# Graph network, adjacency stage: a block row's sums kept in SBUF and stored once, loads and one-hot stores issued by SyncE

### What is the reference?

```python
def _L1_gnn_ref(x, edge_index):            # 5 steps; a loop at each node is added to the edges
    w = dinv[row] * dinv[col]
    m = jax.ops.segment_sum(w[:, None] * h[row], col, num_segments=n)
    h = (1.0 - ALPHA) * m + ALPHA * x
...
def _L2_gnn_ref(feat, edge_weight, src, dst):   # 10 steps
    msg = f[src] * edge_weight[:, None]
    agg = jax.ops.segment_sum(msg, dst, num_segments=n)
    f = (1.0 - ALPHA) * agg + ALPHA * feat_0
```

### What does the change do?

`acc` becomes two halves of one block row each (25 blocks by 128, both kinds of sum). VectorE adds each tile in place into the column of its block; it loads four numbers a group (`row_at`) into registers to find the columns, and the first of them also holds the number of block rows that must have been stored. GpSimd clears `acc` at the start, waits for the last group of a block row, stores the row as one transfer of 3.2 MB and then releases the half. SyncE no longer stores tiles; it issues the loads of the records and the stores of the one-hots, which ScalarE issued before. The slots go from four to six, the PSUM buffers of the sums from two to three, and ScalarE's stages move one or two groups ahead. In the tables the list `entry` gives way to `row_at`.

```diff
@@ -47,7 +47,7 @@
 BIG = 2.0 ** 100
 DW = 98
 SW3 = 49
-SPARE = 4 * G
+KEEP = 64
 T2 = -(-(E // P + NB) // (6 * G)) * (6 * G)
 NG2 = T2 // G
 WHERE = G
@@ -629,24 +629,21 @@
 def tile_tables(nc, mem):
 
 
-    for name, shape, dt in (("where", [1, NG * WHERE], I32), ("spot", [1, T2], I32), ("goes_on", [P, NG], F32),
+    for name, shape, dt in (("where", [1, NG * WHERE], I32), ("row_at", [1, NG * G], I32), ("spot", [1, T2], I32), ("goes_on", [P, NG], F32),
                             ("fresh", [P, NG], F32), ("last", [1, NB], I32)):
         mem[name] = nc.alloc_sbuf_tensor("m_" + name, shape, dt)
     with ExitStack() as ctx:
         def sb(name, shape, dt=F32):
             return ctx.enter_context(nc.sbuf_tensor(name, shape, dt))
 
-        is_last = sb("is_last", [1, T])
-        spare = sb("spare", [1, T])
-        real = sb("real", [1, T])
-        entry = sb("entry", [1, T])
+        odd = sb("odd", [1, T])
+        odd_i = sb("odd_i", [1, T], I32)
         dblk = sb("dblk_t", [1, T])
         sblk = sb("sblk_c", [1, T])
         sums_at = sb("sums_at", [1, T2])
         bank = sb("bank", [1, T2])
         upto = sb("upto", [1, NB, NG])
         groups = sb("groups", [1, NB])
-        s_iota = ctx.enter_context(nc.semaphore("s_iota"))
         s_tab = ctx.enter_context(nc.semaphore("s_tab"))
         pair = mem["pair"][0:1, :]
         where = mem["where"][:].rearrange("o (g k) -> o g k", k=WHERE)
@@ -655,12 +652,6 @@
             return row[:].rearrange("o (g j) -> o g j", j=G)
 
         with nc.Block() as block:
-            @block.gpsimd
-            def _(pool):
-
-                nc.gpsimd.iota(spare[:], [[0, T // SPARE], [1, SPARE]], base=NB * ROW, channel_multiplier=0,
-                               allow_small_or_imprecise_dtypes=True).then_inc(s_iota, 1)
-
             @block.vector
             def _(dve):
                 v = nc.vector
@@ -668,7 +659,6 @@
                 ch.note(v.memset(mem["keep"][:, 0:1], 0.0))
                 ch.note(v.tensor_tensor(mem["keep"][:, 1:T], mem["pair"][:, 1:T], mem["pair"][:, 0:T - 1],
                                         ALU.is_equal))
-                ch.note(v.memset(is_last[:], 0.0))
 
 
                 sblk_g = mem["sblk_t"][:].rearrange("p (g j) -> p g j", j=G)[:, :, 0]
@@ -679,19 +669,17 @@
                                         mem["iota"][0:1, 0:NB].unsqueeze(2).to_broadcast([1, NB, NG]), ALU.is_le))
                 ch.step(v.tensor_reduce(groups[:], upto[:], X, ALU.add))
                 ch.step(v.tensor_scalar(mem["last"][:], groups[:], 1.0, None, ALU.subtract))
+                ch.note(v.tensor_copy(odd_i[:], mem["sblk_t"][0:1, :]))
+                ch.step(v.scalar_tensor_tensor(dblk[:], mem["sblk_t"][0:1, :], -float(NB), pair, ALU.mult, ALU.add))
+
+                ch.note(v.tensor_scalar(sblk[:], mem["sblk_t"][0:1, :], 1.0, float(KEEP), ALU.max, ALU.mult))
+                ch.step(v.tensor_scalar(odd_i[:], odd_i[:], 1, None, ALU.bitwise_and))
+                ch.step(v.tensor_copy(odd[:], odd_i[:]))
+                row_at = mem["row_at"][:].rearrange("o (g j) -> o g j", j=G)
+                ch.step(v.scalar_tensor_tensor(odd[:], odd[:], float(NB), dblk[:], ALU.mult, ALU.add))
+                ch.note(v.tensor_copy(row_at[:, :, 1:G], by_group(odd)[:, :, 1:G]))
+                ch.step(v.tensor_tensor(row_at[:, :, 0], by_group(odd)[:, :, 0], by_group(sblk)[:, :, 0], ALU.add))
                 ch.step(v.tensor_scalar(sblk[:], mem["sblk_t"][0:1, :], float(NB - 1), None, ALU.min))
-                ch.step(v.tensor_tensor(is_last[:, 0:T - 1], pair[:, 1:T], pair[:, 0:T - 1], ALU.not_equal))
-                ch.step(v.scalar_tensor_tensor(real[:], pair, float(PAIRS), is_last[:], ALU.is_lt, ALU.mult))
-                dve.wait_ge(s_iota, 1)
-
-                ch.step(v.scalar_tensor_tensor(entry[:], sblk[:], float(ROW - NB), pair, ALU.mult, ALU.add))
-                ch.step(v.tensor_tensor(entry[:], entry[:], spare[:], ALU.subtract))
-                ch.step(v.tensor_tensor(entry[:], entry[:], real[:], ALU.mult))
-                ch.step(v.tensor_tensor(entry[:], entry[:], spare[:], ALU.add))
-                ch.step(v.tensor_copy(mem["entry"][:], entry[:]))
-                ch.step(v.scalar_tensor_tensor(dblk[:], mem["sblk_t"][0:1, :], -float(NB), pair, ALU.mult, ALU.add))
-
-
                 ch.step(v.tensor_scalar(where[:, :, 1:G], by_group(dblk)[:, :, 1:G], float(DW), None, ALU.mult))
                 ch.step(v.tensor_scalar(sblk[:], sblk[:], float(SW3), None, ALU.mult))
                 ch.step(v.scalar_tensor_tensor(where[:, :, 0], by_group(dblk)[:, :, 0], float(DW * FIRST),
@@ -709,7 +697,8 @@
 def adjacency(nc, mem):
 
 
-    SLOTS = 4
+    SLOTS = 6
+    SUMS = 3
     with ExitStack() as ctx:
         room = Room(nc, ctx, "a_")
         rec = room.sb("rec", [P, SLOTS, G, META])
@@ -717,79 +706,80 @@
         hs_wide = room.sb("hs_wide", [P, 2, G, P])
         hd_weighted = room.sb("hd_weighted", [P, 2, G, P])
         turned = room.sb("turned", [P, SLOTS, G, HOT, P], BF16)
-        acc = room.sb("acc", [P, SLOTS * G, 2 * P])
+        acc = room.sb("acc", [P, 2, 2 * NB, P])
         ptr = [room.ps(f"ptr{b}", [P, G, 2, P], BF16) for b in range(2)]
-        sums = [room.ps(f"sums{b}", [P, G, 2 * P]) for b in range(2)]
-        s_rec, s_oht, s_out = ([room.sem(f"{name}{b}") for b in range(SLOTS)] for name in ("s_rec", "s_oht", "s_out"))
+        sums = [room.ps(f"sums{b}", [P, G, 2 * P]) for b in range(SUMS)]
+        s_rec, s_oht = ([room.sem(f"{name}{b}") for b in range(SLOTS)] for name in ("s_rec", "s_oht"))
         s_second = room.sem("s_second")
         s_weighted = room.sem("s_weighted")
-        s_hs, s_wide, s_hot, s_ptr, s_sums, s_turned, s_acc, s_init = (
-            room.sem(n) for n in ("s_hs", "s_wide", "s_hot", "s_ptr", "s_sums", "s_turned", "s_acc", "s_init"))
-
-        def store(engine, tiles):
-
-            def stage(n, b, first):
-                _, at = nc.values_load_multi_w_load_instructions(
-                    mem["entry"][0:1, bass.ds(n * G + tiles[0], len(tiles))], engines=[engine.engine], min_val=0,
-                    max_val=NB * ROW + SPARE - 1,
-                    skip_runtime_bounds_check_because="tile_tables takes them from pairs and spare places")
-                for k, j in enumerate(tiles):
-                    engine.wait_ge(s_acc, n * G + (j + 1))
-                    place = mem["ADJ"][bass.ds(at[k], ROW)].rearrange("(p h d) c -> p h d c", p=P, h=2)
-                    engine.dma_start(place[:, :, 0], acc[:, b * G + j].rearrange("p (h c) -> p h c", h=2)
-                                     ).then_inc(s_out[b], 16)
-            return stage
+        s_hs, s_wide, s_hot, s_ptr, s_sums, s_turned, s_acc = (
+            room.sem(n) for n in ("s_hs", "s_wide", "s_hot", "s_ptr", "s_sums", "s_turned", "s_acc"))
+        s_zero, s_row, s_kept, s_due = (room.sem(n) for n in ("s_zero", "s_row", "s_kept", "s_due"))
 
         with nc.Block() as block:
             @block.gpsimd
             def _(pool):
 
+                nc.gpsimd.memset(acc[:].rearrange("p h k c -> p (h k c)"), 0.0).then_inc(s_zero, 1)
                 nc.gpsimd.dma_start(mem["META"], mem["meta"][:]).then_inc(s_second, 16)
                 nc.gpsimd.dma_start(mem["PLACE2"], mem["place2"][:]).then_inc(s_second, 16)
+                pool.wait_ge(s_zero, 1)
+                pool.sem_inc(s_kept, 1)
+                whole = mem["ADJ"].rearrange("(s p h d) c -> s p h d c", s=NB, p=P, h=2)
+                for s in range(NB):
+                    _, last = nc.values_load_multi_w_load_instructions(
+                        mem["last"][0:1, s:s + 1], engines=[pool.engine], min_val=0, max_val=NG - 1,
+                        skip_runtime_bounds_check_because="tile_tables counts the groups of a block")
+                    group = pool.snap(last[0] & 511).with_bounds(min_val=0, max_val=NG - 1)
+                    pool.wait_ge(s_acc, group * G + G)
+                    pool.sem_inc(s_due, 1)
+                    nc.gpsimd.dma_start(whole[s], acc[:, :, (s % 2) * NB:(s % 2 + 1) * NB]).then_inc(s_row, 16)
+                    pool.wait_ge(s_row, 16 * (s + 1))
+                    pool.sem_inc(s_kept, 1)
                 pool.wait_ge(s_second, 32)
 
             @block.sync
             def _(sp):
-                in_turns(sp, [(store(sp, (0, 1, 2, 3)), 0)], SLOTS)
+                def load(n, b, lap):
+                    if past(lap, 1):
+                        sp.wait_ge(s_weighted, n - (SLOTS - 1))
+                    sp.dma_start(rec[:, b], numbers(mem, n, CW, GATES)).then_inc(s_rec[b], 16)
+
+                def store_turned(n, b, lap):
+                    sp.wait_ge(s_turned, n + 1)
+                    sp.dma_start(mem["OHT"][bass.ds(n, 1)].rearrange("g p c -> p (g c)"),
+                                 turned[:, b].rearrange("p g k c -> p (g k c)")).then_inc(s_oht[b], 16)
+
+                laps(sp, [(load, 0), (store_turned, 4)], SLOTS)
```

(87 more changed lines are left out.)

### Where does the old version spend its time?

How to read it: one execution, slowest core, us unless ns; L and a number is a source line. 1 busy time by engine, 2 the same in 40 slices (tenths; PEclk the granted TensorE clock), 3 DMA queues, 4 the chain that set the end, 5 groups by cost and what they waited for, 6 DMA issues and landing times. The chain is left out here.

```text
span 10489.7 us, 325649 instructions
## 1 busy us (share of the span) xinstructions
PE 7567.5 (72%) x107650; PEld 6145.6 (59%) x107651; DVE 5964.3 (57%) x19883; ACT 3702.8 (35%) x13000; POOL 4653.2 (44%) x6218
## 2 busy tenths in 40 slices
PE   2999975666665867994996798599578788843332
PEld 1777754555555756993995798499434344433332
DVE  6444457777775778996997899699700100011111
ACT  3222215666662324772663576277300000100000
POOL 0677760000004653551552455155266566346665
PEclk9999998767777988996997899699799999755555
DMA  8222226777777976992993798399488899411112
GB/s 316 59 59 59 60 48 199 220 220 220 219 220 215 310 229 193 261 247 76 260 261 107 214 261 227 96 261 263 120 333 340 314 361 365 159 32 18 18 18 18
DMA packets 2230019, 1959.97 MB, mean 187 GB/s; under 512 B 1473446, under 2 KB 1872326, under 8 KB 2191078
## 3 DMA queue, kind: packets, MB, share of 16 engines
q1 hardware_dynamic: 1872642, 1712.86, 53.1%
q10 hardware_dynamic: 252000, 173.83, 5.5%
q0 software_dynamic: 105216, 71.18, 3.7%
HBM read 1481.79 MB, written 473.73 MB: 186 GB/s over the span
## 5 line engine op out<-in xcount | busy, mean ns | idle before, releaser
L1615 POOL TENSOR_TENSOR s_rest<-s_msg 128x196 f32<-128x196 f32 x1488 | 762.5, 512 | 1920.6 <-ACT s_msg L1597 1868.8
L1207 PE MATMUL s_gotd<-m_table_d,s_hot 128*128 x17856 | 1362.9, 205 | 203.2 <-DMA s_hot<-OHT 193.5
L1597 ACT ACTIVATE s_msg<-s_gotd,s_es 128x49 f32<-128x49 f32 x5952 | 1304.6, 303 | 48.4
L1207 PE MATMUL s_gotq<-m_table_s,s_hot 128*128 x17856 | 1279.3, 185 | 7.5 <-issue 7.5
L1207 PEld LDWEIGHTS s_gotd<-m_table_d,s_hot 128*128 128x128 bf16 x17856 | 989.0, 96 | 288.8 <-DMA s_hot<-OHT 195.0
L1877 POOL DMA_INDIRECT REC<-m_sums x800 | 949.8, 1187 | 354.1 <-issue 347.2
L456 POOL DMA_INDIRECT REC<-rec,place x800 | 943.0, 1179 | 329.7 <-issue 214.9
L2140 POOL DMA_INDIRECT l_row<-H,l_rec x816 | 784.2, 961 | 628.7 <-DMA l_rec<-REC 303.8
L1910 PE MATMUL p_acc<-p_row,p_feats 128*64 128x512 f32 (+1 forms) x4032 | 899.8, 570 | 164.1 <-DMA p_row<-ADJ 161.9
L1648 DVE TENSOR_REDUCE s_tops<-s_mt 128x512 f32 (+1 forms) x1488 | 1013.6, 681 | 6.3 <-PE s_mt L1558 6.3
L1207 PEld LDWEIGHTS s_gotq<-m_table_s,s_hot 128*128 128x128 bf16 x17856 | 992.2, 97 | 6.1 <-issue 6.1
(11 more groups left out here) (418 smaller groups left out, 19927.9 us busy)
## 6 DMA issues: line engine op xcount, KB each, us to landing
s_hot<-OHT SPq DMA_DIRECT2D x1488, 384.0 KB
p_row<-ADJ SPq DMA_DIRECT2D x288, 1600.0 KB
ADJ<-a_acc SPq DMA_DIRECT2D x1488, 128.0 KB
s_rec<-REC SPq DMA_DIRECT2D x1488, 98.0 KB
OHT<-a_turned ACTq DMA_DIRECT2D x372, 384.0 KB
g_hot<-OHT SPq DMA_DIRECT2D x372, 384.0 KB
REC<-fill SPq DMA_DIRECT2D x124, 624.0 KB, 10.2
g_rec<-REC SPq DMA_DIRECT2D x372, 108.0 KB
```

Source lines behind the costliest of these rows:

```text
L1207: last = nc.tensor.matmul(out, hot, table[k][:, bass.ds(at, w)], start=(k == 0), stop=(k == 2))
L1597: last = nc.scalar.activation(msg[:, b % KEPT, j], gotd[b % KEPT][:, j, SW:2 * SW], ACT.Copy, scale=es[:, b % 2, j:j + 1])
L1615: nc.gpsimd.tensor_tensor(rest[:, b % KEPT].rearrange("p g w -> p (g w)"), msg[:, b % KEPT].rearrange("p g w -> p (g w)"), upper(msg[:, b ...
```

### What were the times without the change?

| what | value |
|---|---|
| time, median of 3 | 10487.99 us |
| span of the profiled execution | 10489.7 us |
| busy in the whole span | PE 72%, DVE 57%, POOL 44%, ACT 35% |
| in 2400 to 2800 us, within the adjacency stage | PE busy 258.58 us, DVE 298.31, ACT 254.06, POOL 0 |
| the same stretch | granted TensorE clock 0.74, DMA share 0.75, 220 GB/s |
| DMA issues of the stage | ADJ 1,488 of 128 KB, OHT 372 of 384 KB, rec 372 of 12 KB |
| a register operation on DVE, line 846 | 46 ns |
| best slice of the page, DMA | 365 GB/s |

### What did the forecast say?

ScalarE with its DMA issues was taken to bound the stage, then VectorE: 10488 - 156 (groups) + 25 (row stores) - 2 (tables), about 10355, put at 10345 us; range 10250 to 10430.

### Faster or slower?

| | before | after |
|---|---|---|
| time, median of 4 | 10488.48 us | 10305.60 us |
| span of the profiled execution | 10489.7 us | 10303.6 us |
| first add to last add of the stage | 1610.2 to 3179.0, 1568.8 us | 1603.1 to 3022.1, 1419.0 us |
| a group of four tiles | 4.22 us | 3.81 us |
| last add to GpSimd's first work in the next stage | 7.5 us | 1.3 us |

What follows compares the result with a forecast made beforehand.

Steps and rivals of the forecast that it cites:

- The sum: Whole kernel: 10488 - 156 + 25 - 2, about 10355 us.
- the last 10 us: Whole kernel: forecast put at 10345 us, not about 10355, since VectorE's growth may be less than taken.
- ScalarE's sequencer had set the pace: Stage's groups of four tiles: ScalarE, with its DMA issues, takes 4.12 us a group; about 2.8 us without them.
- The next limit: Stage's groups after the change: VectorE limits, at 3.31 us a group before added register work and loop overhead.
- The step: Stage's 372 groups: from 4.22 to 3.8 us each, with VectorE's added register work, saving 156 us.
- TensorE joined a little: Stage's groups: TensorE, busy about 2.75 us a group, may join VectorE as limit where its clock is low.
- the charge: Row stores in the stage: loads' small packets take turns with each store, costing 1 us a row, 25 us.
- The last row store: End of the stage: padding groups should follow the last row and cover its store.
- 2 us were forecast for the tables: Tables: about one operation fewer, saving 2 us.
- fewer bytes pay nothing in themselves: Stage's stores of sums: 190 MB become 80, with a DMA share of 0.75 before; no gain by itself.

### Why was the prediction right, and what it mis-sized?

The forecast was 10345 us, faster; measured were 10305.6 against 10488.5 us, within the range of 10250 to 10430. That is 183 us gained where 143 were forecast. The sum came to 10355; the last 10 us were taken off because VectorE's growth might be less, and that is not where the time was found.

**Main cause, as forecast: ScalarE's sequencer had set the pace, and was relieved.** Before, ScalarE went round in 4.12 us a group: 2.69 us of widening, weighting and copying, then two DMA issues of 0.39 and 0.59 us and the gaps. Its busy share of 64% in the middle of the stage (254 of 400 us) did not show that. With the two issues put back on ScalarE and everything else of the change kept, the kernel took 10460 us and its adds ran over 1578.5 us, 4.24 us a group, as before (1568.8 us); with the change whole they ran over 1419.0 us. The relief was needed but not enough: without the end of the tile stores it gained 21 us, and with four slots instead of six the whole change gained 65 us, as told below.

**The next limit, as forecast: VectorE.** The step took 3.8 us a group from an undisturbed cycle of 3.31 us plus a register load and register operations; measured were 3.81 us, with an undisturbed cycle of 3.63. This step gave 150 us where 156 were forecast. Its parts lay otherwise than guessed, so that 3.8 came out so near is partly luck: the register load lengthened the way from the sources to the first add by 0.25 us of its 0.34, and the register operations between the chained adds only 0.08 in all; of the other 0.18 us a group, 0.12 are waits for TensorE, and the rest is the loop and groups in which the register load came out longer. With the adds at fixed places, so that VectorE had no register load and no computed addresses (the adjacency is then left out of the result), the cycle was 3.31 us again and the adds took 1285.8 us: without the addressing the stage is 133 us shorter, and that in spite of 38 us of new waits for loads. TensorE joined a little, as guessed: 44 us of waits. Its granted clock in 2000 to 2400 us was 0.73 before, 0.81 after the change, 0.71 with the issues back on ScalarE and 0.92 with fixed places. It rises as the groups come faster; which of the two brings the other no run divides, but after the change TensorE holds VectorE for no more than those 44 us.

**Mis-sized: what the row stores take from the loads.** The forecast charged 25 us, 1 us for each of 25 rows. The mechanism is there: a row store takes some 11 us (with 500 extra stores on GpSimd, it waited 10.4 us for each row store after an issue of 0.7), and loads issued meanwhile come late. With four slots in place of six the time was 10410.7 us, the adds took 101 us longer, and 75 us of that were 23 waits for loads of up to 4.4 us. In the changed kernel VectorE waited 0.3 us for loads in the whole run of the stage. So the charge was zero, because the deeper slots that the same change brought cover it; the forecast put no figure on them. Slots alone are not the whole of it. With six slots but the loads issued by ScalarE, in whose order a load stands two groups ahead of the widening, VectorE waited 26 times for loads, 86.6 us in all (off the path there); with six slots and a VectorE cycle of 3.31 us it waited 24 times, 37.9 us. The last row store, as forecast, was covered by padding groups: it was issued at 2642 us, 380 us before the last add. By the Trainium skill, DMA: Bandwidth & Descriptors, section Queues, rings and completion order, each DMA engine goes round the queues with work packet by packet; the trace agrees in so far as loads on SyncE's queue were held back by a store on GpSimd's, if not for longer than the store took: with four slots the waits ended 10.6 to 10.9 us after a row store was issued, which landed after 10.4 to 10.5 us.

**Left out: the ends of the stage.** The first add starts 7.1 us earlier, 6.0 of which the stage itself starts earlier (its first load is issued at 1586.8 us instead of 1592.8; 2 us were forecast for the tables), and the next stage begins 1.3 us after the last add instead of 7.5, as no tile stores are left to issue and land. Together with the adds this makes 163 of the 186 us between the two profiled spans. The other 23 lie in later stages whose code is the same: 12 up to the propagations, 6 in them, 5 in the relation pass. Over all runs the relation pass alone went from 1189 to 1204 us, so its 5 us can be scatter; the rest stays open.

**The traffic was not the main cause.** The forecast said that fewer bytes pay nothing in themselves. With 64 MB of tile-like stores added by GpSimd, of the 113 MB that the change took away, the adds took 27 us longer, and the time was 10328.1 us. Scaled to the 113 MB that is some 48 us, an estimate from these figures and no measurement. So the traffic may be worth something, but not the bulk of the 150 us, and some of the 27 may be GpSimd's issuing.

**What the forecast did not see: two sequencers stood near the same limit.** With the issues moved off ScalarE in the kernel before, to GpSimd, and the tile stores kept on SyncE, the time fell by only 21 us: SyncE needed 4.1 to 4.2 us there for four tile stores and a register load, just what ScalarE had needed, and 0.25 us of that is a register load that came out longer than before. Moving the issues paid only because the tile stores went away too. That is what the row sums in SBUF bought: above all 1463 fewer issues, and fewer bytes at most in second place.

### What carries over to other kernels?

When an engine also issues DMAs, add its issues and the gaps between them to its work before calling it idle; do the same for SyncE, whose work is nothing else. When one limit is removed, look for a second at the same height: here each half of the change was worth 15 to 21 us alone, and both together 183. And when many small transfers become a few large ones on another queue, give the loads beside them more slots and issue them well ahead: here four slots cost 105 to 115 us that six did not.

### What did the runs show of the hardware?

- A register load on VectorE's sequencer is hardly hidden under work that VectorE has just begun: of its 0.34 us (median) 0.25 show up behind 0.65 us of one-hots, and the computed addresses between chained adds cost 0.08 us in all.
- VectorE's one-hots of the destinations took up to 559 ns with loads and stores issued by GpSimd and 605 ns with 500 extra issues there, against 251 ns at most with 25 row stores. The Trainium skill, SBUF — State Buffer, section Who interferes with whom, says that VectorE and GpSimd share a pair of SBUF ports and that a `tensor_scalar` in one of VectorE's two-port modes and GpSimd block each other; these maxima agree with it, though no run here took the mode away. So does the start of the stage in the changed kernel, where GpSimd clears `acc` from 1586.8 us on for 10.77 us: VectorE's first one-hot of the sources, begun at 1589.2 us, takes 8.48 us and ends with the clearing, where none in the kernel before takes over 0.26 us.

```profile
L723 POOL MEMSET a_acc<- x1: 10765/10765/10765, 1586.8 to 1586.8; 128x12800 f32 x1
...
L819 DVE TENSOR_SCALAR a_turned<-m_iota_bf,a_rec x1488: 234/248/8479, 1589.2 to 3013.3; 128x128 bf16<-128x128 bf16 x186
```
